# Layer-norm statistics on ScalarE, phi and a residual on GpSimd, in a decoder layer on one core

**Profiler page.** The page is one execution under the profiler, slowest core; times in us unless marked ns, Lnnn a source line. Parts: engine busy times, 40 slices in busy tenths (PEclk is TensorE's granted clock), DMA queues, the critical chain, the costliest instruction groups (busy, mean ns, idle before and its releaser), DMA issues. The chain is left out here.

```text
span 265.9 us, 5383 instructions
## 1 busy us (share of the span) xinstructions
PE 196.2 (74%) x1314; PEld 145.0 (55%) x1315; DVE 152.5 (57%) x578; ACT 111.4 (42%) x273; POOL 122.0 (46%) x143
## 2 busy tenths in 40 slices
PE   3799999695969697859866697996998999830000
PEld 1276755363635354537555587896987887720000
DVE  0368879888888897975576333234334443230960
ACT  1770536343443334427524254526455355400161
POOL 8404011216455463737737555353555444471670
PEclk9997999999999999999999999999999999995555
DMA  6999990150708070601131222121222121115531
GB/s 181 349 302 333 321 327 18 38 185 19 242 11 249 1 246 14 220 2 61 33 106 56 73 71 80 51 76 47 82 81 70 50 69 50 42 41 163 172 99 58
DMA packets 31348, 31.17 MB, mean 117 GB/s; under 512 B 3216, under 2 KB 27792, under 8 KB 31232
## 3 DMA queue, kind: packets, MB, share of 16 engines
q1 hardware_dynamic: 26224, 23.66, 29.7%
q0 software_dynamic: 2528, 5.22, 5.5%
q10 hardware_dynamic: 2576, 2.06, 2.8%
HBM read 13.10 MB, written 16.78 MB: 112 GB/s over the span
## 5 line engine op out<-in xcount | busy, mean ns | idle before, releaser
L537 POOL DMA_INDIRECT y_rows<-prod,ridx x46 | 44.1, 958 | 45.4 <-DVE ridx L1406 34.0
L810 PE MATMUL ps<-w_sb,g_sb 128*128 x368 | 46.4, 277 | 5.0 <-ACT g_sb L1002 3.2
L1002 ACT ACTIVATE g_sb<-ps,b_sb 128x256 f32<-128x256 f32 x92 | 36.1, 477 | 31.9 <-PE ps L796 18.2
L810 PEld LDWEIGHTS ps<-w_sb,g_sb 128*128 128x128 f32 x368 | 43.2, 192 | 7.4 <-issue 7.1
L1416 DVE TENSOR_TENSOR ysum<-ps,b_sb 128x256 f32<-128x256 f32 x23 | 9.8, 424 | 54.8 <-remote 33.6
L492 POOL DMA_INDIRECT x_rows<-pay,rowi x32 | 35.3, 1102 | 11.6 <-issue 7.8
L608 PE MATMUL ps<-kv,upto 128*128 128x512 f32 x64 | 33.3, 624 | 0.4 <-DVE kv L1065 0.4
L794 PE MATMUL ps<-xeT,w_hi 128*128 128x256 f16 x92 | 25.2, 274 | 7.1 <-issue 3.6
L795 PE MATMUL ps<-xeT,w_hi 128*128 128x256 f16 x92 | 25.1, 273 | 0.0
L796 PE MATMUL ps<-xeT,w_lo 128*128 128x256 f16 x92 | 25.1, 273 | 0.0
L1099 DVE TENSOR_TENSOR prod<-qn,ps 128x512 f32<-128x512 f32 x32 | 21.6, 681 | 3.5 <-PE ps L608 2.5
(11 more groups left out here) (156 smaller groups left out, 366.1 us busy)
## 6 DMA issues: line engine op xcount, KB each, us to landing
x_rows<-padding SPq DMA_DIRECT2D x9, 1040.0 KB, 6.3
kv<-x_rows SPq DMA_DIRECT2D x23, 130.0 KB
w_raw<-w_dram SPq DMA_DIRECT2D x1, 2048.0 KB, 9.6
xT_sb<-xT_dram SPq DMA_DIRECT2D x8, 128.0 KB
x_sb<-x_dram SPq DMA_DIRECT2D x8, 128.0 KB
x_all<-pay SPq DMA_DIRECT2D x8, 128.0 KB, 2.3
x_rows<-padding SPq DMA_DIRECT2D x1, 910.0 KB, 5.1
ctx_sb<-ctxT_dram ACTq DMA_DIRECT2D x1, 768.0 KB, 6.2
```

The lines of the kernel that those rows point to most:

```text
L537: pool.indirect_dma_start(y_rows, bass.IndirectOffsetOnAxis(ap=ridx[r][:, t:t + 1], axis=0), y_sb[r][:, t, :], None).then_inc(returned[r], 16)
L810: last = pe.matmul(y_bank(j, r)[:, t * P:(t + 1) * P], g, w2_sb[:, bass.ds(e * FF + f * P, P)], start=(f == 0), stop=(f == FC - 1))
L1002: act.activation(g_sb[r % 2][:, f * ET:(f + 1) * ET], h_bank(j, r)[f], ACT.Gelu, bias=b1_sb[:, bass.ds(e * FC + f, 1)], scale=1.0 / W1_SCA ...
```

**Timings so far.**

| | before |
|---|---|
| median of three runs | 274.2 us |
| the profiled execution | 267.78 us, span 265.9 us |
| TensorE matmul busy | 196.2 us (74%) |
| VectorE busy | 152.5 us (57%) |
| ScalarE busy | 111.4 us (42%) |
| GpSimd busy | 122.0 us (46%) |
| 80 to 110 us (30 us, in the loop): TensorE, VectorE, ScalarE, GpSimd busy | 24.65, 25.67, 12.40, 16.14 us |

**Task.**

```python
q, k = elu(q) + 1.0, elu(k) + 1.0             # phi
kv_cumsum = cumsum(einsum('blhd,blhe->blhde', k, v), axis=1)
k_cumsum  = cumsum(k, axis=1)
out = einsum('blhd,blhde->blhe', q, kv_cumsum) / clip(einsum('blhd,blhd->blh', q, k_cumsum), 1e-06, None)
x = layernorm(x + out @ Wo.T)                 # first residual r1, x1
v, t = x @ Wv.T + bv, ctx @ Wt.T + bt
x = layernorm(x + (v @ t.T) / max(|v| |t|, 1e-8))   # second residual r2, x2
x = layernorm(x + moe(x))                     # top 2 of 8 experts
```

**Patch.** For phi, ScalarE makes relu(-x), relu(x) and exp(-relu(-x)) in place of exp(x) and relu(x); from pair 3 on GpSimd adds the two, before it was VectorE with min(exp, 1) + relu. GpSimd adds the second residual in the steps. The statistics in the steps are no longer VectorE's bn_stats and bn_aggr: ScalarE makes minus the mean by a Copy pass with an accumulated sum, then the sum of squares about it by a Square pass, for each of the four tiles. GpSimd makes ve and rstd as before and then mean times rstd. In TensorE's order the first cumulation of a step stands ahead of the turns of x2 and x1. Behind the last step the forms of before remain.

```diff
 # gpsimd
+            def scale_of(n, second):
+                ...
+                pool.tensor_scalar(ve[:, lo:hi], ssq[:, lo:hi], 1.0 / P, LN_EPS, ALU.mult, ALU.add).then_inc(ve_ok, 1)
+                pool.wait_ge(ve_ok, n)
+                pool.tensor_tensor(rstd[:, lo:hi], ve[:, lo:hi], half[:, 0:hi - lo], ALU.pow).then_inc(rstd_ok, 1)
+                pool.wait_ge(rstd_ok, n)
+                pool.tensor_tensor(nmr[:, lo:hi], nmean[:, lo:hi], rstd[:, lo:hi], ALU.mult).then_inc(nmr_ok, 1)
+            def features(n, p):
+                ...
+                pool.tensor_tensor(phi[p][:, :, :], e_qk[:, :, :], r_qk[:, :, :], ALU.add).then_inc(phi_ok, 1)
+            def residual2(m, p):
+                ...
+                pool.tensor_tensor(r2[p][:, :, :], ucos[:, :, :], x1[p][:, :, :], ALU.add).then_inc(r2_ok, 1)
                 if s3:
                     ivn_of(n - 2)
+                    residual2(n - 2, p)
+                if s0 and not (at(n, 0) or at(n, 1)):
+                    features(n + 1, 1 - p)
                 if s2:
-                    rstd_of(n, s2, s3)
+                    scale_of(n, s3)
                 if s4:
                     sent_before(n - 3, 1 - p, h - 2 + p)
                     scatter(n - 3, 1 - p, h - 2 + p, 1 - p)
 # tensor
                 if s2:
                     attend(n - 1, 0)
+                if s1:
+                    cum_kv(n, 0)
                 if s4:
                     turn_x2(n - 3, 1 - p)
                 if s3:
                     turn_x1(n - 2, p)
-                if s1:
-                    cum_kv(n, 0)
-                if s3:
                     cross_v(n - 2, s4)
 # scalar
             def qkv_out(n):
                 ...
-                act.activation(e_qk[:, :, :], QKV[:, :, 0:2 * P], ACT.Exp).then_inc(qkv_read, 1)
+                act.activation(n_qk[:, :, :], QKV[:, :, 0:2 * P], ACT.Relu, scale=-1.0).then_inc(neg_ok, 1)
                 act.activation(r_qk[:, :, :], QKV[:, :, 0:2 * P], ACT.Relu).then_inc(qkv_read, 1)
+                act.wait_ge(neg_ok, n + 1)
+                act.activation(e_qk[:, :, :], n_qk[:, :, :], ACT.Exp, scale=-1.0).then_inc(qkv_read, 1)
+            def means(m1, m2, p):
+                act.wait_ge(y_read, m1 + 1)
+                for t in range(2):
+                    act.activation(passed[:, t, :], r1[:, t, :], ACT.Copy, scale=-1.0 / P,
+                                   accum_out=nmean[:, t:t + 1]).then_inc(mean_ok, 1)
+                if m2 is not None:
+                    act.wait_ge(r2_ok, m2 + 1)
+                    ...
+            def squares(m1, m2, p):
+                for t in range(2):
+                    act.wait_ge(mean_ok, means_before(m1) + t + 1)
+                    act.activation(passed[:, 4 + t, :], r1[:, t, :], ACT.Square, bias=nmean[:, t:t + 1],
+                                   accum_out=ssq[:, t:t + 1]).then_inc(mv1_ok, 1)
+                ...
                 if s0:
                     qkv_out(n + 1)
                 ...
+                if s2:
+                    means(n - 1, n - 2 if s3 else None, p)
+                    squares(n - 1, n - 2 if s3 else None, p)
                 if s3:
                     norm2(n - 2, p, h - 1, p)
                 if s2:
 # vector
             def features(n, p):
-                dve.scalar_tensor_tensor(out=phi[p][:, :, :], in0=e_qk[:, :, :], scalar=1.0, in1=r_qk[:, :, :],
-                                         op0=ALU.min, op1=ALU.add).then_inc(phi_ok, 1)
+                dve.tensor_tensor(phi[p][:, :, :], e_qk[:, :, :], r_qk[:, :, :], ALU.add).then_inc(phi_ok, 1)
                 if s3:
                     cosines(m3)
-                    residual2(m3, p)
-                    stats2(m3, p, 0)
-                    stats2(m3, p, 1)
-                    moments2(n)
                 if s2:
                     residual1(m2, 1 - p, h - 1 + p)
-                    stats1(m2, 0)
-                    stats1(m2, 1)
-                    moments1(n)
                 ...
-                if s0:
+                if at(n, 0) or at(n, 1):
                     features(n + 1, 1 - p)
                 if s1:
                     weigh(n, 2)
-                if s2:
-                    shifts(n, s2, s3)
```

More of the change, by code:

```diff
@@ L114, in decoder_layer @@
         x_sb = [sb(f"x_sb{p}", [P, 2, P]) for p in range(2)]
+        n_qk = sb("n_qk", [P, 2, 2 * P])
         e_qk = sb("e_qk", [P, 2, 2 * P])
@@ L132, in decoder_layer @@
         nmr = sb("nmr", [P, 4])
+        nmean = sb("nmean", [P, 4])
+        ssq = sb("ssq", [P, 4])
+        passed = sb("passed", [P, 8, P])
         x1 = [sb(f"x1{p}", [P, 2, P]) for p in range(2)]
@@ L247, in decoder_layer @@
             sem(n) for n in ("gate_ps", "gdif_ok", "gexp_ok", "member_ok", "macc_ok", "pos_ps", "pos_read", "row_ok"))
-        apart, w_ok, msum_ok, share_ok = sem("apart"), sem("w_ok"), sem("msum_ok"), sem("share_ok")
+        apart, w_ok, msum_ok, share_ok, neg_ok = sem("apart"), sem("w_ok"), sem("msum_ok"), sem("share_ok"), sem("neg_ok")
         sent, returns_ok = sem("sent"), sem("returns_ok")
@@ L251, in decoder_layer @@
         scattered = [sem(f"scattered{p}") for p in range(3)]
-        norm_in, st1_in, wcos_ok, r2_ok, st2_in, gate_in, row_in = (
-            sem(n) for n in ("norm_in", "st1_in", "wcos_ok", "r2_ok", "st2_in", "gate_in", "row_in"))
+        norm_in, st1_in, wcos_ok, r2_ok, st2_in, gate_in, row_in, mean_ok = (
+            sem(n) for n in ("norm_in", "st1_in", "wcos_ok", "r2_ok", "st2_in", "gate_in", "row_in", "mean_ok"))
         cnt_read, table_ok, tsteps = sem("cnt_read"), sem("table_ok"), sem("tsteps")
@@ L478, in rstd_of @@
                 pool.tensor_tensor(rstd[:, lo:hi], ve[:, lo:hi], half[:, 0:hi - lo], ALU.pow).then_inc(rstd_ok, 1)
+            def scale_of(n, second):
+                lo, hi = 0, 4 if second else 2
+                pool.wait_ge(mv1_ok, 2 * n)
+                if second:
+                    pool.wait_ge(mv2_ok, 2 * (n - 1))
+                wait_apart(pool, (x1_ok, 2 * (n - 1)), (x2_ok, 2 * (n - 2)))
+                pool.tensor_scalar(ve[:, lo:hi], ssq[:, lo:hi], 1.0 / P, LN_EPS, ALU.mult, ALU.add).then_inc(ve_ok, 1)
[3 more added lines that the diff above has]
+                pool.tensor_tensor(nmr[:, lo:hi], nmean[:, lo:hi], rstd[:, lo:hi], ALU.mult).then_inc(nmr_ok, 1)
             def ivn_of(m):
@@ L482, in ivn_of @@
                 pool.tensor_tensor(ivn[:, :], vn2[:, :], half[:, 0:2], ALU.pow).then_inc(ivn_ok, 1)
+            def features(n, p):
+                pool.wait_ge(kv_ok, 2 * n - 2)
+                pool.wait_ge(qn_ok, n - 1)
+                pool.wait_ge(qkv_read, 3 * n + 2)
+                pool.tensor_tensor(phi[p][:, :, :], e_qk[:, :, :], r_qk[:, :, :], ALU.add).then_inc(phi_ok, 1)
+            def residual2(m, p):
+                pool.wait_ge(dot_read, m + 1)
+                pool.wait_ge(x1_ok, 2 * (m + 1))
+                at_least(pool, x2_ok, 2 * (m - 1))
+                pool.tensor_tensor(r2[p][:, :, :], ucos[:, :, :], x1[p][:, :, :], ALU.add).then_inc(r2_ok, 1)
             def sent_before(m, p, h):
@@ L930, in cosine_scale, with means_before @@
                                    scale=ivn[:, t:t + 1]).then_inc(wcos_ok, 1)
+            def means(m1, m2, p):
[6 more added lines that the diff above has]
+                    for t in range(2):
+                        act.activation(passed[:, 2 + t, :], r2[p][:, t, :], ACT.Copy, scale=-1.0 / P,
+                                       accum_out=nmean[:, 2 + t:3 + t]).then_inc(mean_ok, 1)
+            def squares(m1, m2, p):
+                for t in range(2):
+                    act.wait_ge(mean_ok, means_before(m1) + t + 1)
+                    act.activation(passed[:, 4 + t, :], r1[:, t, :], ACT.Square, bias=nmean[:, t:t + 1],
+                                   accum_out=ssq[:, t:t + 1]).then_inc(mv1_ok, 1)
+                if m2 is not None:
+                    for t in range(2):
+                        act.wait_ge(mean_ok, means_before(m1) + t + 3)
+                        act.activation(passed[:, 6 + t, :], r2[p][:, t, :], ACT.Square, bias=nmean[:, 2 + t:3 + t],
+                                       accum_out=ssq[:, 2 + t:3 + t]).then_inc(mv2_ok, 1)
+            def means_before(m):
+                return 0 if at(m, 0) else 4 * m - 2
             def high_w1(e):
@@ L1115, in moments1 @@
             def moments1(n):
-                wait_apart(dve, (st1_in, 2 * n), (ve_ok, n - 1))
+                wait_apart(dve, (st1_in, 2), (ve_ok, n - 1))
                 for t in range(2):
@@ L1159, in moments2 @@
             def moments2(n):
-                wait_apart(dve, (st2_in, 2 * (n - 1)), (ve_ok, norm_events(n) - 1))
+                wait_apart(dve, (st2_in, 2 * (n - PAIRS + 1)), (ve_ok, norm_events(n) - 1))
                 for t in range(2):
```

**Outcome.** The kernel now needs 11.7% more time.

The changed kernel took 306.2 us (median of ten runs, 302.1 to 312.1) against 272.8 us (median of ten, 269.8 to 275.7): ratio 1.117, 95% interval 1.110 to 1.124. The profiled execution took 303.74 us, its span is 301.9 us, 36.0 us more than that of before. That is more than the 33.4 us between the medians: the profiled execution of the kernel before, 267.78 us, was faster than all ten.

What follows compares the result with a forecast made beforehand. A chain over all engines, with none full, was taken to set the step. Net 2.4 us in four loop steps (9.6 us), 2 us in steps 1 and 2 and 0.5 us in the last gave 12 us: 286 us, range 279 to 294.

Steps and rivals of the forecast that it cites:

- The step of the forecast that failed: Loop of steps: net 2.4 us more in each of four steps, 9.6 us in all.
- The last step: Last step, which has no q, k, v output: loses about 0.5 us.
- its two terms for the chain: Loop step's chain: statistics on ScalarE add 2.8 us, the first cumulation ahead of the turns gives back about 0.4 us.
- The chain: Loop of steps: no engine is full; a chain over all engines sets the step, 13.93 us from one `nmr` to the next.
- the opposite case: Loop: VectorE's queue sets the step; 3.8 us less there shrinks steps about 1 us each, 268 us; chance of faster 0.06.
- The statistics' term: ScalarE behind the q, k, v output: eight 128x128 passes at 0.45 us, 3.6 us in all; 2.8 us more per step.
- The order's term: TensorE's order in a step: the first cumulation, now ahead of the turns, gives back about 0.4 us.
- The first steps: Steps 1 and 2, dense with VectorE work: they gain some relief, so a loss of 2 us was put there.

**Why the prediction had the side right and the size wrong.**

**The main cause.** Both layer norms' statistics stand in ScalarE's order behind the q, k, v output, in the one chain that sets the step (one round of the loop over pairs of row tiles). That lengthens the chain by about 0.9 us a loop step, TensorE waits 1.9 to 2.3 us for x2, the second layer norm's output, instead of 0.7 to 1.0, and its granted clock, 1.00 in every loop step of before, falls to 0.50 in part of each. The links of the chain that TensorE carries then take up to twice as long. With the statistics back on VectorE and the rest of the change kept, the kernel took 279.3 us instead of 306.2, at a clock of 1.00 in the steps; with the statistics where the change put them and idle TensorE filled with unread matmuls, 288.4 us, and the five steps traced took 76.2 us instead of 92.9 (before 69.8). The forecast was 286 us (279 to 294), the result 306.2. The traces show one execution each, but the clock does not hang on that one: its mean over the launch was 0.82 to 0.85 in all twelve executions of the changed kernel, and 0.93 to 0.95 in the seven of the kernel before that ran beside the experiments.

The step of the forecast that failed is the loop's: 2.4 us more in each of its four steps, 9.6 us in all. It measured 19.1 us in the traces. The last step lost 4.0 us instead of 0.5, all up to the end of step 2 8.5 instead of 2, and the part behind the steps, which the sum left out, 4.4.

The third step of the loop, from one mean times rstd (`nmr`) to the next, cut at two points of the chain, for before, after, and after with the filled waits (each from its timeline, in us):

| stretch | before | after | after, clock kept at 1.00 |
|---|---|---|---|
| `nmr` to the cosines' scale | 8.05 | 9.85 | 7.64 |
| to the first q, k pass on ScalarE | 1.12 | 3.44 | 1.22 |
| to the next `nmr` | 5.15 | 6.27 | 6.28 |
| sum | 14.32 | 19.56 | 15.14 |

The lines of the last column's two cuts; its `nmr` stand at 86.17 and 101.31 us:

```profile
93.81 0.69 ACT L971 ACTIVATE wcos<-itn_row,ivn 128x128 f32 x2 [2.22 <-POOL ivn L499]
...
95.03 0.60 ACT L915 ACTIVATE n_qk<-ps 128x512 f32<-128x512 f32 x1 [0.27 <-PE ps L626]
```

Over the three loop steps that kept a clock of 1.00 with the filled waits, the mean is 14.17 us before, 18.66 after and 15.03 with the waits filled: 3.6 us of the 4.5 us lost are the clock's, 0.9 the longer chain's. The forecast had 2.4 us for that longer chain. So its two terms for the chain were together too large, and the clock, which it left out, was larger than both.

**The chain: right.** The forecast said that a chain over all engines sets the step, not VectorE's queue. VectorE's busy time in this step fell from 12.03 to 9.89 us, and the step became 5.2 us longer, 0.8 us with the clock kept at 1.00. That refutes the opposite case, that VectorE's relief would shorten the steps. Five unread copies, 1.11 us, put into this chain of the kernel before made its steps 0.7 us longer where the clock stayed at 1.00.

**The statistics' term: right in kind, too large.** The last stretch of the table was to grow by 2.8 us; it grew by 1.12 (1.13 at full clock), and by 1.0 to 1.3 in the other loop steps. The eight passes were put at 0.45 us each, 3.6 us, from the 478 ns of a single pass. In the trace they take 2.82 us (110.44 to 113.26), accumulator reads included: neighbouring passes overlap. They also began 1.75 us behind the first q, k pass, where 2.0 was counted, and from their end to the next `nmr` it took 1.70 us, where 2.05 was counted. Working from the mean of one instruction where many follow each other overstates a sum; their starts, here 0.30 us apart for the means and about 0.38 for the squares, are the better measure.

**The order's term: not shown by itself.** Putting the first cumulation ahead of TensorE's turns (transposes) of x2 and x1 was to give back 0.4 us. With the waits filled, at a clock of 1.00, the first stretch is 0.41 us shorter than before, but VectorE's relief is in that too. In the one loop step that kept a clock of 1.00 with the old order restored, the first stretch took 7.81 us; in the same step with the new order and the filled waits it took 7.43. That is 0.38 us, from one pair of steps that differ in the filling as well. And with the statistics back on VectorE, the new order at a clock of 1.00 had a first stretch of 8.46 to 8.51 us, about 0.5 longer than before. On the clock the order did harm: with the old one restored the changed kernel took 298.9 us, 7.3 less, and the clock's mean rose to 1.00 in one loop step and 0.90 in three. TensorE's wait for x2 was longer there, 2.8 to 3.1 us, since a matmul that had filled part of it no longer stood there. How the clock answers to one long wait or to several shorter ones is not settled by these runs.

**The clock: the missing term.** The sum took each TensorE link at its length of before, when the granted clock had been 1.00 in every loop step, and had no term for the clock. It did not ask whether a longer chain would leave TensorE idle enough to lose it. In the table this is nearly all that the second stretch grew by, and what turned the first from 0.41 us shorter to 1.80 us longer: 19.56 - 15.14 = 4.42 us of the 5.24 us that the step lost. The Trainium skill, in "TensorE: Matmul & The Clock Gate" (section "What's actually happening"), says that the array's clock is gated by how busy the engine has been lately and has two levels, 1.2 and 2.4 GHz. This case's trace agrees with the two levels: 0.50 and 1.00, and a value between them only where a window holds both; in windows of 0.1 us it goes from 1.00 to 0.50 within the one that begins at 99.1 us.

**The first steps: too small.** Steps 1 and 2 together were put at a loss of 2 us, less than the 2.4 us of one loop step, because VectorE's relief was to help them. The first `nmr` came 9.0 us later, and the step behind it was 0.5 us shorter. From the end of the first residual to that `nmr` it took 6.60 us instead of 2.43: in step 1 ScalarE also copies four rows of context norms out of PSUM, the last at 39.57 to 40.17 us, and only then, in its order, come the means. That is 4.2 of the 9.0 us, and the same 6.60 us stand in the traces with the filled waits and with the old order. The other 4.8 us had passed by then, with TensorE at the lower clock: the context projection took 6.16 us instead of 3.65. This varies from one execution to the next. In the kernel before with nothing but five unread copies added from step 2 on, it took 5.44 us; it is not put down to the change here.

**Behind the steps: not in the sum.** The experts' part was taken as unchanged; it grew by 4.4 us, with the clock at 0.50 from 184.5 to 191.3 us, in and behind a TensorE wait of 4.66 us; the kernel before had 1.00 from the steps to the end of TensorE's work. In the four other kernels traced, whose code behind the steps is the same or nearly so, this part took 149.9 to 155.9 us, against 147.0 before and 151.5 after. The kernel before with only the five unread copies is among them, with 150.5. So a growth of this size comes without the change as well; whether the change brings part of it about is open.

**What to carry to other kernels.**

When a chain over several engines sets a loop's time, an engine with idle time is not free to take work: what counts is where the work stands in that engine's order, here behind the q, k, v output and in front of x1. A forecast of a longer wait on TensorE needs a second sum, with its links at half the granted clock; here that was 3.6 us a loop step against 0.9 for the delay itself. To tell the two apart, fill TensorE's waits with matmuls that nobody reads and look at the granted clock in windows cut at the loop's period.

**What the runs showed of the hardware that was not expected.**

- The clock stayed at 0.50 for about 10 us (99.1 to 109.3 us) although the trace shows TensorE at work in all of them. With TensorE's old order its wait for x2 was longer, 2.8 to 3.1 us instead of 1.9 to 2.3, and yet the clock lost less: means of 0.89 to 1.00 over the five steps instead of 0.61 to 0.81.
- A wait as such did not always bring the clock down. With five unread copies added to the chain of the kernel before it fell in two of five steps; TensorE's wait for x2 was 1.56 and 1.64 us in those two and 1.87 us in the three in which the clock stayed at 1.00. With the statistics back on VectorE TensorE waited 1.7 to 1.9 us for VectorE's products in each of the five steps, at a clock of 1.00.
- A ScalarE pass with an accumulated sum is followed by a read of the accumulator of 0.20 us, which overlaps its neighbours: two such Copy passes start 0.30 us apart.
- GpSimd added two 128x512 tiles in 1.27 us, VectorE in 0.69 us. The Trainium skill, "Trainium Architecture — The Big Picture" (section "The five engines, in one table"), calls GpSimd 2x slower than VectorE on such streams; the trace shows 1.8x. It cost the steps next to nothing here: with phi on GpSimd and the statistics back on VectorE the five steps took 70.5 us, before 69.8.
